# Graph attention with LayerNorm on one core: the opening of the kernel in another order

**Profile.** The page is one execution under the profiler, slowest core; times in us unless marked ns, Lnnn a source line. Parts: engine busy times, 40 slices in busy tenths (PEclk is TensorE's granted clock), DMA queues, the critical chain, the costliest instruction groups (busy, mean ns, idle before and its releaser), DMA issues.

```text
span 160.2 us, 2920 instructions
## 1 busy us (share of the span) xinstructions
PE 148.2 (93%) x742; PEld 104.6 (65%) x742; DVE 140.5 (88%) x462; ACT 138.7 (87%) x293; POOL 84.3 (53%) x133
## 2 busy tenths in 40 slices
PE   7977899999999999999999999999999999999900
PEld 6435567585858677685948586776859495767800
DVE  4788859989898989899898989898998989898980
ACT  3779999999999999999999999999999999997200
POOL 2130120385674737493856747374938567454960
PEclk9999999999999999999999999999999999999975
DMA  5999965092745536483828455353820202010231
GB/s 147 311 349 364 364 229 211 14 307 72 253 140 203 185 138 204 107 290 78 301 79 261 132 203 186 132 208 91 302 65 4 68 0 68 0 52 18 65 99 42
DMA packets 25473, 25.39 MB, mean 158 GB/s; under 512 B 873, under 2 KB 17262, under 8 KB 25454
## 3 DMA queue, kind: packets, MB, share of 16 engines
q1 hardware_dynamic: 25424, 25.17, 48.1%
q10 hardware_dynamic: 30, 0.01, 0.0%
HBM read 20.98 MB, written 4.19 MB: 157 GB/s over the span
## 4 chain that ended last, share of the span: by engine, by line
PE 82%; DVE 5%; POOL 5%; ACT 3%; issue 2%; DVEq 0%
PE oT_ps L399 32%; PE pT_ps L391 16%; PE ring L384 8%; PE ring L382 8%; PE ring L383 8%; PE o_ps L408 4%; PE xT_ps L362 4%; POOL y_sb L317 2%; PE pT_ps L423 2%; DVE lift_sb L674 1%; POOL rstd L314 1%; DVE e_sb L682 1%; POOL rstd L323 1%; ACT p_sb L529 1%; ACT pT_sb L537 1%
## 5 line engine op out<-in xcount | busy, mean ns | idle before, releaser
L674 DVE SCALAR_TENSOR_TENSOR lift_sb<-adj_sb,lift_sb 128x512 f32<-128x512 int32 x64 | 46.4, 725 | 9.8 <-ACT lift_sb L521 9.8
L399 PE MATMUL oT_ps<-pT_sb,x_sb 128*128 128x512 f32 x120 | 53.9, 592 | 0.0
L529 ACT ACTIVATE p_sb<-e_sb,low_all 128x512 f32<-128x512 f32 x64 | 46.6, 735 | 1.1 <-DVE low_all L682 1.0
L521 ACT ACTIVATE lift_sb<-ring,c_lift 128x512 f32<-128x512 f32 x64 | 44.6, 698 | 2.3 <-DVE c_lift L759 0.2
L682 DVE CUSTOM_DVE_ANT_0 e_sb<-ring,lift_sb 128x512 f32<-128x512 f32 x64 | 43.9, 686 | 1.7
L391 PEld LDWEIGHTS pT_ps<-ident,p_sb 128*128 128x128 f32 x256 | 30.3, 141 | 12.4 <-ACT p_sb L529 6.0
L305 POOL TENSOR_SCALAR halves<-halves,a_sign 128x1024 fp32r<-128x1024 f32 x15 | 22.4, 1492 | 29.1 <-DVE halves L690 29.1
L399 PEld LDWEIGHTS oT_ps<-pT_sb,x_sb 128*128 128x128 f32 x120 | 22.7, 189 | 22.9 <-issue 21.6
L391 PE MATMUL pT_ps<-ident,p_sb 128*128 128x128 f32 x256 | 36.3, 273 | 1.3 <-ACT pT_sb L537 1.1
L537 ACT COPY pT_sb<-pT_ps 128x512 f32<-128x512 f32 x64 | 36.0, 590 | 1.5 <-PE pT_ps L391 1.5
L317 POOL TENSOR_SCALAR y_sb<-y_sb,neg_mean,rstd 128x128 f32<-128x128 f32 x60 | 31.9, 546 | 1.6
(11 more groups left out here) (88 smaller groups left out, 123.7 us busy)
## 6 DMA issues: line engine op xcount, KB each, us to landing
adj_sb<-in_adj_dram SPq DMA_DIRECT2D x15, 1024.0 KB, 5.5
x_sb<-in_x_dram SPq DMA_DIRECT2D x16, 256.0 KB, 5.8
out_dram<-y_sb SPq DMA_DIRECT2D x15, 256.0 KB, 2.3
adj_sb<-in_adj_dram SPq DMA_DIRECT2D x4, 256.0 KB, 5.7
out_dram<-y_sb SPq DMA_DIRECT2D x1, 128.0 KB, 2.3
out_dram<-y_sb SPq DMA_DIRECT2D x2, 64.0 KB, 1.5
w_rows<-in_L_gnn_time_w_dram ACTq DMA_DIRECT2D x1, 1.2 KB
a_rows<-in_L_gnn_a_rel_dram ACTq DMA_DIRECT2D x1, 2.5 KB
```

Source lines behind the costliest of these rows:

```text
L399: last = nc.tensor.matmul(oT_ps[:], x_sb[b % XBUF][:, c, :], pT_sb[b % 2][:, c, :, :], start=(c == 0), stop=(c == NT - 1))
L521: nc.scalar.activation(lift_sb[at % RING][:], score_bank(b, t)[:], ACT.Relu, bias=c_lift[:], scale=LIFT).then_inc(lift_ready, 1)
L529: nc.scalar.activation(p_sb[k][:, t, :, :].rearrange("p c q -> p (c q)"), e_sb[k][:, t, :], ACT.Exp, bias=low_all[:, at:at + 1], scale=-1. ...
L674: nc.vector.scalar_tensor_tensor(lifted, adj_sb[b % ADJBUF][:, t, :], -1.0, lifted, ALU.add, ALU.add).then_inc(adj_added, 1)
```

**Starting point.**

- median of 3 runs: 162.4 us (162.37 to 162.52)
- the profiled execution: its own time, its span: 161.97 us, 160.2 us
- TensorE matmul busy: 148.2 us, 93%
- VectorE busy: 140.5 us, 88%
- ScalarE busy: 138.7 us, 87%
- GpSimd busy: 84.3 us, 53%
- first `weigh` begins (chain of waits): 18.57 us

**Reference program.**

```python
e_struct = einsum('bid,bjd,rd->bijr', x, x, a_rel)
e_time   = einsum('bijt,rt->bijr', cos(adj[..., None] * time_w), t_rel)
e        = leaky_relu(e_struct + e_time, 0.2)
alpha    = softmax(where((adj >= 1) & (adj <= 5), e[relation adj - 1], -9e15), axis=-1)
out      = layernorm(x + einsum('bij,bjd->bid', alpha, x))
```

**Modification.**

- The absolute value, the minus sign and the quarter turn of the angles: the last VectorE step goes into the Sin activation's scale and bias, and the rounding reads the frequencies times `type_turns`, so that it no longer waits for `theta`.
- ScalarE does the cosines ahead of the two scaled copies of batch 0's turned x; VectorE interleaves the plain copies with the time sum.
- x of batch 1 is loaded second, ahead of the first adjacency tiles, and transposed before the first score. Its rounded half is made by VectorE (`first_high`), and its rest follows at once, both ahead of the first `add_adj`; ScalarE's `high(1)` is gone.
- The turned x of batch 0 lies in `oT_ps` and `pT_ps[0]`, and the score of tile (0, 3) in `oT_ps`, a fourth score bank.
- ScalarE's order in batch 0 is written out anew, and score (1, 2) moves ahead of `transpose_p(0, 3)`.
- Warm-up matmuls go from 6 to 4 at the start, and from 3 behind the x transposes to 1 ahead of them.

```diff
-    WARM_UP = 6
+    WARM_UP = 4
         def score_bank(b, t):
-            return ring[(NT * b + t) % RING]
+            return oT_ps[:].rearrange("p t q -> p (t q)") if (b, t) == (0, 3) else ring[(NT * b + t) % RING][:]
+        def first_xT(t):
+            return oT_ps[:, t, :] if t < 2 else pT_ps[0][:, t, :]
...
             load_x(0)
+            load_x(1)
             load_first_adj(0)
             load_first_adj(1)
-            load_x(1)
             load_first_adj(2)
+            load_x(2)
             load_first_adj(3)
-            load_x(2)
...
-                if NT * b + t >= RING:
+                if NT * b + t >= RING and (b, t) not in ((0, 3), (1, 2)):
                     pe.wait_ge(low_ready, NT * b + t - RING + 1)
...
-            transpose_x(0)
-            for n in range(3):
-                last = nc.tensor.matmul(pT_ps[1][:, 0, :], blank[:], blank[:], start=True, stop=True)
-            last.then_inc(warm, 1)
+            nc.tensor.matmul(pT_ps[1][:, 0, :], blank[:], blank[:], start=True, stop=True).then_inc(warm, 1)
+            first_transpose_x()
+            transpose_x(1)
             score(0, 0)
             pe.wait_ge(c_step, 3)
             nc.tensor.transpose(o_ps[:, 1, 0:R], c_wide[:], ident[0:R, 0:R]).then_inc(c_done, 1)
             score(0, 1)
-            transpose_x(1)
             score(0, 2)
             score(0, 3)
...
                 transpose_p(b, 2)
+                if b == 0:
+                    score(1, 2)
                 transpose_p(b, 3)
-                score(b + 1, 2)
+                if b >= 1:
+                    score(b + 1, 2)
...
-                nc.scalar.activation(turns[:], theta[:], ACT.Sin).then_inc(cos_ready, 1)
+                act.wait_ge(quarter_ready, 1)
+                nc.scalar.activation(turns[:], theta[:], ACT.Sin, bias=quarter_turn[:], scale=-1.0).then_inc(cos_ready, 1)
...
-            scaled_xT()
             cosines()
+            scaled_xT(0)
+            scaled_xT(1)
             nc.scalar.activation(table[:, 1:2], ones_col[:], ACT.Exp).then_inc(table_ready, 1)
             act.wait_ge(c_ready, 1)
             lift(0, 0)
             lift(0, 1)
-            high(1)
+            lift(0, 2)
             exponents(0, 0)
-            lift(0, 2)
+            lift(0, 3)
+            copy_pT(0, 0)
             exponents(0, 1)
-            lift(0, 3)
+            lift(1, 0)
             exponents(0, 2)
-            for b in range(LAST):
+            copy_pT(0, 1)
+            exponents(0, 3)
+            copy_pT(0, 2)
+            copy_pT(0, 3)
+            lift(1, 1)
+            high(2)
+            lift(1, 2)
+            exponents(1, 0)
+            lift(1, 3)
+            exponents(1, 1)
+            exponents(1, 2)
+            copy_oT(0)
+            for b in range(1, LAST):
...
+            def time_terms_and_plain_xT():
+                nc.vector.tensor_scalar(a_sign[:], a_cols[:, 0:1], 0.0, 2.0, ALU.is_ge, ALU.mult).then_inc(a_step, 1)
+                dve.wait_ge(t_in, 16)
+                dve.wait_ge(cos_ready, 1)
+                nc.vector.tensor_tensor(turns[:], turns[:], t_rows[:], ALU.mult).then_inc(c_step, 1)
...
+                plain_xT(1)
+                dve.wait_ge(c_step, 1)
+                nc.vector.reduce_sum(c_sum[:], turns[:], axis=AX.X).then_inc(c_step, 1)
+                plain_xT(0)
...
+            def first_high():
+                dve.wait_ge(root_ready, 1)
+                dve.wait_ge(xT_done, 3)
+                nc.vector.tensor_scalar(halves[1][:, 0, :].rearrange("d (t p) -> d t p", t=NT), xT_ps[:],
+                                        root_a[:], None, ALU.mult).then_inc(first_high_ready, 1)
...
             columns_of_a()
-            plain_xT()
-            dve.wait_ge(ones_ready, 2)
-            sum_terms()
+            time_terms_and_plain_xT()
             root_of_a()
+            first_high()
             dve.wait_ge(c_done, 1)
             nc.vector.tensor_scalar(c_lift[:], o_ps[:, 1, 0:1], LIFT / BIG, None, ALU.mult).then_inc(c_ready, 1)
+            rest(1)
             nc.vector.tensor_copy(c_rel[:], o_ps[:, 1, 0:R]).then_inc(c_ready, 1)
             for t in range(NT):
                 add_adj(0, t)
                 add_score(0, t)
-                if t == 0:
-                    rest(1)
```

More of the change, by code:

```diff
@@ L71, in gnn_resnorm_kernel @@
         half = sb("half", [P, 1], f32)
+        quarter_turn = sb("quarter_turn", [R, 1], f32)
         root_0 = sb("root_0", [P, 1], f32)
@@ L80, in gnn_resnorm_kernel @@
         type_no = sb("type_no", [R, 1], f32)
+        type_turns = sb("type_turns", [R, 1], f32)
         theta = sb("theta", [R, T], f32)
@@ L155, in gnn_resnorm_kernel @@
         root_done = sem("root_done")
+        first_high_ready = sem("first_high_ready")
         warm = sem("warm")
@@ L159, in gnn_resnorm_kernel @@
         cos_ready = sem("cos_ready")
+        quarter_ready = sem("quarter_ready")
         c_step = sem("c_step")
@@ L351, in _, with first_transpose_x @@
         def _(pe):
+            def first_transpose_x():
+                pe.wait_ge(x_in[0], 16)
+                for t in (0, 1):
+                    last = nc.tensor.transpose(first_xT(t), x_sb[0][:, t, :], ident[:])
+                last.then_inc(xT_done, 1)
+                for t in (2, 3):
+                    last = nc.tensor.transpose(first_xT(t), x_sb[0][:, t, :], ident[:])
+                last.then_inc(xT_done, 1)
             def transpose_x(b):
                 pe.wait_ge(x_in[b % XBUF], 16 * (b // XBUF) + 16)
-                if b == 1:
-                    pe.wait_ge(whole_act, 2)
-                    pe.wait_ge(whole_dve, 2)
                 if b >= 2:
@@ L359, in transpose_x @@
                 for t in range(NT):
[L361 to L364, removed]
+                    last = nc.tensor.transpose(xT_ps[:, t, :], x_sb[b % XBUF][:, t, :], ident[:])
                 last.then_inc(xT_done, 1)
@@ L372, in score @@
                     pe.wait_ge(signed_ready, b)
-                if NT * b + t >= RING:
+                if NT * b + t >= RING and (b, t) not in ((0, 3), (1, 2)):
                     pe.wait_ge(low_ready, NT * b + t - RING + 1)
-                to = score_bank(b, t)[:]
+                to = score_bank(b, t)
                 if b == 0:
@@ L495, in _, with scaled_xT @@
             act.dma_start(t_rows[:], t_rel).then_inc(t_in, 16)
[L497 to L504, removed]
+            def scaled_xT(n):
+                act.wait_ge(a_ready, 2)
+                act.wait_ge(xT_done, n + 1)
+                if n == 1:
+                    act.wait_ge(whole_dve, 1)
+                nc.scalar.mul(whole[0][:, 1, 2 * n * P:(2 * n + 2) * P].rearrange("d (t p) -> d t p", t=2),
+                              (oT_ps, pT_ps[0])[n][:, 2 * n:2 * n + 2, :], a_scaled[:]).then_inc(whole_act, 1)
             def high(b):
@@ L508, in high @@
                 act.wait_ge(xT_done, b + 2)
-                if b == 1:
+                if b == 2:
                     act.wait_ge(root_ready, 1)
@@ L520, in lift @@
                     act.wait_ge(low_ready, at - RING + 1)
-                nc.scalar.activation(lift_sb[at % RING][:], score_bank(b, t)[:], ACT.Relu, bias=c_lift[:],
+                nc.scalar.activation(lift_sb[at % RING][:], score_bank(b, t), ACT.Relu, bias=c_lift[:],
                                      scale=LIFT).then_inc(lift_ready, 1)
@@ L615, in angles @@
                 a, q = theta[:], turns[:]
-                dve.wait_ge(type_ready, 2)
+                dve.wait_ge(type_ready, 3)
                 dve.wait_ge(w_in, 16)
-                angle(nc.vector.tensor_scalar(a, w_rows[:], type_no[:], None, ALU.mult))
-                angle(nc.vector.tensor_scalar(q, a, 1.0 / TWO_PI, ROUND, ALU.mult, ALU.add))
+                nc.vector.tensor_scalar(a, w_rows[:], type_no[:], None, ALU.mult).then_inc(angle_step, 1)
+                nc.vector.tensor_scalar(q, w_rows[:], type_turns[:], ROUND, ALU.mult, ALU.add).then_inc(angle_step, 1)
+                steps[0] = 2
+                dve.wait_ge(angle_step, 2)
                 angle(nc.vector.tensor_scalar(q, q, -ROUND, None, ALU.add))
@@ L622, in angles, with columns_of_a, plain_xT @@
                     angle(nc.vector.scalar_tensor_tensor(a, q, -part, a, ALU.mult, ALU.add))
-                angle(nc.vector.scalar_tensor_tensor(q, a, -1.0, a, ALU.mult, ALU.max))
-                nc.vector.tensor_scalar(a, q, -1.0, TWO_PI / 4, ALU.mult, ALU.add).then_inc(angle_ready, 1)
-            def sum_terms():
+                nc.vector.scalar_tensor_tensor(a, a, -1.0, a, ALU.mult, ALU.max).then_inc(angle_ready, 1)
+            def columns_of_a():
+                dve.wait_ge(a_done, 1)
+                nc.vector.tensor_copy(a_cols[:], o_ps[:, 0, 0:R]).then_inc(a_ready, 1)
+                nc.vector.tensor_scalar(a_scaled[:], o_ps[:, 0, 0:1], 1.0 / BIG, None, ALU.mult).then_inc(a_ready, 1)
+                dve.wait_ge(a_ready, 1)
```

(31 more changed lines are left out.)

**Forecast.** TensorE was taken to bound the kernel from the first weigh on, with ScalarE and VectorE handing tiles to each other before. The 1.0 us ScalarE is ahead, plus a little, took about 1.1 us off 162.4: 161.3 us, range 160.5 to 162.3.

**After the run.** Run time went up by 0.95%.

| | before | after |
|---|---|---|
| median (runs) | 162.38 us (8) | 163.77 us (8) |
| lowest to highest | 162.01 to 162.55 us | 163.32 to 164.70 us |
| profiled execution: own time, span | 161.97, 160.2 us | 163.75, 162.0 us |
| TensorE matmul busy | 148.2 us | 150.5 us |
| VectorE, ScalarE busy | 140.5, 138.7 us | 141.5, 138.3 us |

After to before the ratio is 1.0095, 95% interval [1.0068, 1.0122]: the changed kernel is slower by 1.4 us, where 1.1 us less was forecast.

What follows compares the result with a forecast made beforehand.

Steps and rivals of the forecast that it cites:

- TensorE's rate in the head: Head: no term in the sum; TensorE running slow with fewer warm-up matmuls appears only in the case giving 162.9 us.
- The way to the other side: Head: fewer warm-up matmuls or awaited batch 1 x slow TensorE; with late adjacency tiles, 162.9 us; slower given 0.08.
- The other half of that sentence: Head: TensorE waits for x of batch 1, wanted before the first score, and adjacency tiles also come late; within 162.9 us.
- The table load 0.5 us earlier and the first relu at 7.05 us: ScalarE's head: Sin done in an earlier gap, plain copies sooner; relu at 7.05 instead of 7.58 us if c_lift keeps up.
- The first weigh 2 us earlier, most of it lost again by the first turn back: Batch 0: weigh 2 us or more earlier; weighed copy at 21.0 instead of 22.04 us; TensorE then waits about 1.5 us.
- The sum of 1.1 us: Whole kernel: ScalarE's 1.0 us lead that TensorE can keep, plus a little, gives about 1.1 us off 162.4.
- Every later batch follows the first weigh: After the first weigh: TensorE works without a gap, so time moves by what first weigh and first turn back move.

**Why the prediction was wrong.**

The main cause of the outcome is the new warm-up: four matmuls at the start instead of six, and one blank matmul ahead of the x transposes instead of three behind them. Put alone into the kernel before, it made it slower by 2.2 us, 164.56 against 162.39 us, ratio 1.0140 [1.0111, 1.0170]. Taken back alone from the changed kernel, it left 161.39 us against 163.77 us, 2.4 us less. The rest of the change is worth 0.8 to 1.0 us the other way: 0.8 us with the new warm-up (163.77 against 164.56 us), 1.0 us with the old one (161.39 against 162.39 us). What remains is 1.4 us slower. The interval of the last pair is wide, 0.9973 [0.9942, 1.0004], as four of its ten executions took 162.3 to 162.9 us.

**TensorE's rate in the head: this step failed.** The sum had no term for the new warm-up: it took TensorE's matmuls in the head as fast as in the kernel before, and left the slow case to a way to the other side. With four warm-up matmuls TensorE was idle for 0.88 us until `a_rows` had landed, and the first score then took 2.08 us instead of 1.13; its rows were at the slow rate until about 11 us. The first relu came at 9.43 us and the third at 11.95. With the old warm-up in the changed kernel they came at 7.46 and 9.10 us: 1.97 us of the delay was there at the first relu, and 0.88 us more came by the third. This 2.85 us is the whole difference of the two profiled executions (163.75 and 160.90 us), and the first turn back shows it too (24.65 against 21.81 us).

Of the 1.97 us, 0.65 us was there when the x transposes began (4.76 against 4.11 us), nearly all of it the blank matmul ahead of them; slow transposes brought it to 1.05 us at the start of the first score, and the slow score itself, on which `c_lift` waits, to about 2.0. The 0.88 us behind it has two causes in the trace that end together. The second and third relu waited 0.97 and 0.17 us for slow scores, and VectorE's first `add_adj`, beside GpSimd's work on batch 1, took 1.58 us where it took 0.71 with the old warm-up. Which of them held the next exponent is not shown; by these rows either alone would have. In the old order with the new warm-up the second relu waited 1.12 us for its slow score.

Which part of the warm-up matters is not shown in full. In the kernel before, four matmuls at the start instead of six cost 0.6 us (162.99 against 162.35 us), and together with one blank matmul ahead of the x transposes instead of three behind them 2.2 us, at about the same idle time (0.58 and 0.55 us). So the length of the idle time alone does not explain the loss.

The Trainium skill ("TensorE: Matmul & The Clock Gate", section "Part 1: The HAM clock gate") says that the array's default is its lower rate of 1.2 GHz, that activity releases it to 2.4 GHz, and that the point of change varies from run to run. The durations of this case agree on the two levels, 2.08 against 1.13 us for one score. They also agree on the varying point: in two traced executions whose TensorE rows are alike up to 4.11 us, both with six warm-up matmuls, the x transposes that follow took 0.44 us in one and 0.69 us in the other. The Trainium skill puts the price of the slow start, in the same section, below 1% of a typical kernel's span; here the new warm-up alone added 2.2 us to 162.39, or 1.3%, and for this kernel the measurement decides.

**The way to the other side, 162.9 us at a chance of 0.08, was the right one by name and too small in both numbers.** It said that TensorE would run slow with fewer warm-up matmuls and that `c_lift` and the relus would come later. It was priced at 0.5 us over 162.4 and came to 1.4 us over. The slow score could have been priced from the rows of the warm-up in the kernel before: the twelve rows of the start took 2.93 us (0.24 us each), the six behind the x transposes 0.83 us (0.14 us each). By that ratio a score of 1.13 us costs, as an estimate, 0.8 us more, and two scores stand ahead of the second relu. The trace has 0.95 us more for the first. The other half of that sentence did not happen: no wait for x of batch 1 or for an adjacency tile appears in the head. The load that TensorE did wait for was `a_rows`, and it waited longer for it in the new order: 0.88 us idle, against 0.55 us in the old order with the same warm-up.

**The table load 0.5 us earlier and the first relu at 7.05 us: wrong in size even without the slow clock.** With the old warm-up put back the table load began at 5.84 us (5.90 before) and the relu at 7.46 us (7.58 before). The second scaled copy still waits for the first plain copy, and that for the transposes of x, as before; the table load, with the Sin out of its way, gained 0.06 us. Also `c_lift` was ready only at 7.4 us.

**The first weigh 2 us earlier, most of it lost again by the first turn back: right, once the warm-up is taken back.** The first weigh began at 16.45 us (18.41 before), its copy at 21.19 us against a forecast 21.0, held by ScalarE's last exponent, which waited 0.35 us for VectorE. The turn back began at 21.81 us (22.96 before), 1.15 us earlier. It began 1.83 us after the transposes that follow the weigh, where before it began 1.12 us after them (19.98 to 21.81 and 21.84 to 22.96 us). So TensorE waited about 0.7 us there, not the 1.5 us forecast. All but 0.12 us of the gain arises behind the first relu, in batch 0. Which part of the change there brings it (the rounding of batch 1 done ahead, the fourth score bank, ScalarE's order) was not tried apart.

**The sum of 1.1 us: near for the order alone, not for the change, and with a term that missed.** With the old warm-up the new order took 161.39 us, ratio 0.9973 [0.9942, 1.0004]; with six warm-up matmuls and no other blank one it took 161.41 us, ratio 0.9942 [0.9923, 0.9961]. Both medians are close to the 161.3 us forecast, but only the second is clearly faster than before; the interval of the first just touches no gain and leaves out the 0.7% forecast. That the medians come so near is in part luck, as the head gave 0.12 us of the 0.5 us expected of it.

**Every later batch follows the first weigh: right.** From the first turn back to the last full weigh the chain takes 119.0 us after and 118.8 us before, so nearly all that was lost early was lost for good.

**What to carry to other kernels.**

Warm-up matmuls are part of the critical path's timing: before taking any away or moving them, see in the rows whether they fill the time until the first operand lands, whether one now stands ahead of work that is waited for, and whether TensorE's matmuls behind them are at the fast rate. One trace is not enough for that, as the fast rate came at different times in executions that were alike up to it. Price the bad case from the rows at the slow rate, not from a guess. When a change does several things, sum each by itself: here one small part cost over twice what the rest gained.

**What the runs showed that was not expected.**

- In the changed kernel's trace the fast rate came at about 11 us instead of 4.1, behind 2.1 us of warm-up and 0.88 us idle, though TensorE worked from 4.0 us on with one pause of 0.25 us. In the old order with four warm-up matmuls and 0.58 us idle it came at about 7 us, and with the whole new warm-up and 0.55 us idle only at about 11 us.
- With three blank matmuls instead of one behind the idle time of the changed kernel, the scores were fast from 7.75 us on, and the kernel was faster, 163.14 us, though its x transposes began 0.8 us later.
- The point of the rise moves without any change ahead of it. With six warm-up matmuls and the same instructions on TensorE up to 4.11 us, the two x transposes there took 0.44 us in one traced execution and 0.69 us in another.
- The granted clock stood at 1.00 in all these stretches. Only the durations tell the slow head from the fast one.
- The changed kernel's runs spread more, 163.32 to 164.70 us against 162.01 to 162.55 us before, and so did those of the new order with the old warm-up, 160.90 to 162.93 us. That the spread comes from a rise at different times is only an argument; no two executions of one kernel were traced.
